# Values' accumulator bank joins the maxima's ring of PSUM banks; the four parts are added in SBUF

**Profiler page.** The page is one execution under the profiler, slowest core; times in us unless marked ns, Lnnn a source line. Parts: engine busy times, 40 slices in busy tenths (PEclk is TensorE's granted clock), DMA queues, the critical chain, the costliest instruction groups (busy, mean ns, idle before and its releaser), DMA issues. The chain is left out here.

```text
span 1693.3 us, 24518 instructions
## 1 busy us (share of the span) xinstructions
PE 1571.1 (93%) x8240; PEld 1157.2 (68%) x8240; DVE 1055.8 (62%) x1917; ACT 748.4 (44%) x1168; POOL 481.4 (28%) x474
## 2 busy tenths in 40 slices
PE   6987789999968978999999979899999999999998
PEld 5776689999956754333333346678888888888886
DVE  5877733222238978999999945655555557454446
ACT  5654323333225435777777753443333332323232
POOL 1120023323226862122211023242233233333332
PEclk8999789999988988999999989999999999999999
DMA  8995326654245765555555421452333345422221
GB/s 278 340 342 212 106 82 229 240 200 158 81 172 171 252 182 146 123 127 127 129 124 129 105 66 80 168 180 86 128 99 118 127 177 204 163 93 70 72 69 50
DMA packets 127896, 254.17 MB, mean 150 GB/s; under 512 B 49232, under 2 KB 63184, under 8 KB 119072
## 3 DMA queue, kind: packets, MB, share of 16 engines
q1 hardware_dynamic: 121536, 232.16, 42.9%
q0 software_dynamic: 6240, 20.45, 3.7%
HBM read 284.02 MB, written 102.63 MB: 228 GB/s over the span
## 5 line engine op out<-in xcount | busy, mean ns | idle before, releaser
L1356 DVE TENSOR_REDUCE early_top<-r_ring 128x1 f32<-128x512 f32 x480 | 300.1, 680 | 24.2 <-PE r_ring L1365 20.8
L2094 ACT ACTIVATE r_probs<-r_st 128x1024 f32<-128x1024 f32 x256 | 247.7, 1022 | 72.9 <-PE r_st L2032 71.9
L48 PE MATMUL f_bank<-late_xnT,late_weights 128*128 128x512 f32 x1056 | 252.5, 392 | 0.0
L48 PEld LDWEIGHTS f_bank<-late_xnT,late_weights 128*128 128x128 f32 x1056 | 196.7, 188 | 41.0 <-issue 0.7
L2864 DVE TENSOR_TENSOR attn_rows<-attn_rows,f_bank 128x512 f32<-128x512 f32 x132 | 90.8, 688 | 193.9 <-PE f_bank L48 130.8
L48 PE MATMUL m_bank<-w_place,m_xT 128*128 x936 | 168.4, 329 | 3.0 <-DVE m_xT L1247 3.0
L48 PEld LDWEIGHTS m_bank<-w_place,m_xT 128*128 128x128 f32 x936 | 153.6, 190 | 6.8 <-issue 3.6
L2858 ACT ACTIVATE attn_rows<-f_bank 128x512 f32<-128x512 f32 x132 | 78.9, 598 | 178.9 <-PE f_bank L56 124.4
L1365 PEld LDWEIGHTS r_ring<-early_slots 48*128 48x128 f32 x352 | 59.0, 184 | 128.9 <-DVE early_top L1356 123.9
L3069 POOL TENSOR_TENSOR wout_split<-attn_rows,wout_split 128x512 fp32r<-128x512 f32 x66 | 85.6, 1297 | 187.0 <-ACT wout_split L3045 187.0
L1365 PE MATMUL r_ring<-early_slots 48*128 48x512 f32 x352 | 130.6, 448 | 6.6 <-DVE early_top L1356 0.3
(11 more groups left out here) (342 smaller groups left out, 2730.5 us busy)
## 6 DMA issues: line engine op xcount, KB each, us to landing
w_place<-expert_split SPq DMA_DIRECT2D x72, 1408.0 KB
w_place<-expert_split SPq DMA_DIRECT2D x36, 1024.0 KB
late_w_dram<-late_weights SPq DMA_DIRECT2D x11, 1920.0 KB, 6.3
expert_split<-w_place SPq DMA_DIRECT2D x10, 1408.0 KB, 9.0
w_place<-expert_split SPq DMA_DIRECT2D x36, 384.0 KB
late_weights<-late_w_dram SPq DMA_DIRECT2D x11, 1024.0 KB, 5.1
late_weights<-late_w_dram SPq DMA_DIRECT2D x11, 896.0 KB, 4.8
early_slots<-y_rows SPq DMA_DIRECT2D x16, 512.0 KB, 6.5
```

Source lines behind the costliest of these rows:

```text
L48: last = nc.tensor.matmul(out, l, r, start=(i == 0), stop=(i == len(passes) - 1))
L1356: return nc.vector.tensor_reduce(self.top[g % 2][:, q, h:h + 1], bank[:], AXIS_X, ALU.max, negate=True)
L2094: nc.scalar.activation(probs[k][:, 2 * pair:2 * pair + 2, :], st_ps[pair][:], ACT.Exp, scale=SCALE).then_inc(exp_done, 1)
```

**Starting point.**

| what | value |
|---|---|
| median of 3 runs (lowest to highest) | 1695.37 us (1694.77 to 1697.47) |
| the profiled execution's own time, and its span | 1694.99 us, 1693.3 us |
| busy, share of the span: PE / DVE / ACT / POOL | 93% / 62% / 44% / 28% |
| maxima reductions, DVE, x480 | 300.1 us busy, 680 ns each, 24.2 us idle before them |
| exponentials, ACT, x256 | 247.7 us busy, 1022 ns each, 72.9 us idle before them |
| values' matmuls, PE, x1024 | 135.6 us busy |
| first and last exponential of the stage | start at 646.0 and 988.2 us |

**Computes.**

```python
scale = 1.0 / np.sqrt(HEAD_DIM)                       # 4 batches, 32 heads of 16, 512 queries, 512 keys
logits = jnp.einsum('bqhd,bkhd->bhqk', q, k) * scale
w = jax.nn.softmax(logits, axis=-1)
attn = jnp.einsum('bhqk,bkhd->bqhd', w, v)
return attn.reshape(b, n, N_HEADS * HEAD_DIM) @ Wout + bout
```

**Modification.** The values' bank becomes the fourth bank of the ring, which now has five uses a quarter: maxima of heads 0, 1 and 2, the values, the maxima of head 3. Each quarter's value product starts afresh, ScalarE copies it to SBUF after the next quarter's two exponentials, the first quarter's into the output tile and the other three into two buffers in turn, and GpSimd adds those three to the output tile. The output tile is stored when the third addition is done. To make room, the rows of reciprocals have one buffer in place of two, and the bias lies in a part of the attention rows that is not yet used. SyncE sends the shift ahead of the store of the output, and the reciprocals are taken a quarter later.

```diff
-        rinv_rows = [sb(f"rinv_rows{i}", [P, S]) for i in range(2)]
-        bout = sb("bout", [P, D])
+        parts = [sb(f"parts{i}", [P, S]) for i in range(2)]
+        rinv_rows = sb("rinv_rows", [P, S])
+        bout = wout.rows[:, TILES - 1, :]
         st_ps = [ps(f"st{i}", [P, 2, S]) for i in range(2)]
-        out_ps = ps("out", [P, S])
-
-        ring_ps = [ps(f"ring{i}", [P, S]) for i in range(3)]
+        ring_ps = [ps(f"ring{i}", [P, S]) for i in range(4)]
+        QUARTER = GROUP + 1
 
         def ring(g, q, h):
 
-            return ring_ps[((g - early.AHEAD) * KT * GROUP + q * GROUP + h) % 3]
+            c = (g - early.AHEAD) * KT + q
+            return ring_ps[(QUARTER * c + (0, 1, 2, 4)[h]) % 4]
+
+        def values_bank(c):
+
+            return ring_ps[(QUARTER * (c + 1) + 3) % 4]
...
+            def add_part(g, k):
+                n = (KT - 1) * g + k - 1
+                pool.wait_ge(part_copied, g * KT + k + 1)
+                wait_count(pool, part_added, n)
+                nc.gpsimd.tensor_tensor(outT[g % 2][:], outT[g % 2][:], parts[n % 2][:], ALU.add).then_inc(part_added, 1)
+
             for g in range(GROUPS):
+                if g:
+                    if g - 1 + AHEAD < GROUPS:
+                        split_shift(g - 1 + AHEAD)
+                    add_part(g - 1, 2)
                 if g < TILES:
-                    nc.gpsimd.tensor_tensor(x[:, g, :], x[:, g, :], bout[:], ALU.add)
+                    nc.gpsimd.tensor_tensor(x[:, g, :], x[:, g, :], bout, ALU.add)
                 elif g < TILES + DK:
                     split_weight(g - TILES)
+                if g:
+                    add_part(g - 1, 3)
                 if g >= 4 and g % 2 == 0:
                     scale((g - 4) // 2)
-                if g + AHEAD < GROUPS:
-                    split_shift(g + AHEAD)
+                add_part(g, 1)
+            add_part(GROUPS - 1, 2)
+            add_part(GROUPS - 1, 3)
             scale(PAIRS - 2)
             scale(PAIRS - 1)
...
             def store_out(g):
-                sp.wait_ge(out_copied, g + 1)
+                sp.wait_ge(part_added, (KT - 1) * (g + 1))
...
                     early.store_shift(sp, g + 1)
+                    early.send_shift(sp, g + 1, (g + 1) % RING)
                 if g:
                     store_out(g - 1)
-                if g + 1 < GROUPS:
-                    early.send_shift(sp, g + 1, (g + 1) % RING)
...
-                    wait_count(pe, max_read, (g - AHEAD) * KT * GROUP + q * GROUP + h - 2)
+                    c = (g - AHEAD) * KT + q
+                    if h < 2:
+                        wait_count(pe, max_read, (c - 1) * GROUP + h + 2)
+                    elif h == 2:
+                        wait_count(pe, part_copied, c - 1)
+                    else:
+                        pe.wait_ge(max_read, c * GROUP + 1)
                     early.maximum(nc, g, s, q, h, ring(g, q, h)).then_inc(max_ready, 1)
 
             def values(g, k):
 
 
-                pe.wait_ge(exp_done, (g * KT + k) * 2 + 2)
-                if k == 0:
-
-                    pe.wait_ge(out_clear, 1)
-                    wait_count(pe, out_copied, g)
+                c = g * KT + k
+                pe.wait_ge(exp_done, 2 * c + 2)
+                pe.wait_ge(max_read, GROUP * min(c + 1, (GROUPS - AHEAD) * KT))
+                wait_count(pe, part_copied, c - 3)
                 for h in range(GROUP):
-                    last = nc.tensor.matmul(out_ps[h * PAD:h * PAD + VCOLS, :], v[:, k, g, h * VCOLS:(h + 1) * VCOLS],
-                                            probs[k][:, h, :], start=(k == 0), stop=(k == KT - 1))
-                if k == KT - 1:
-                    last.then_inc(out_ready, 1)
+                    last = nc.tensor.matmul(values_bank(c)[h * PAD:h * PAD + VCOLS, :], v[:, k, g, h * VCOLS:(h + 1) * VCOLS],
+                                            probs[k][:, h, :], start=True, stop=True)
+                last.then_inc(part_ready, 1)
...
-            def copy_out(g):
-                act.wait_ge(out_ready, g + 1)
-                wait_count(act, out_stored[g % 2], DMA * (g // 2))
-                nc.scalar.activation(outT[g % 2][:], out_ps[:], ACT.Copy).then_inc(out_copied, 1)
+            def copy_part(c):
+                g, k = c // KT, c % KT
+                n = (KT - 1) * g + k - 1
+                act.wait_ge(part_ready, c + 1)
+                if k == 0:
+                    wait_count(act, out_stored[g % 2], DMA * (g // 2))
+                else:
+                    wait_count(act, part_added, n - 1)
+                to = outT[g % 2] if k == 0 else parts[n % 2]
+                nc.scalar.activation(to[:], values_bank(c)[:], ACT.Copy).then_inc(part_copied, 1)
...
             for g in range(GROUPS):
-                exponentials(g, 0, 0)
-                exponentials(g, 0, 1)
-                if g:
-                    copy_out(g - 1)
-                for k in range(1, KT):
+                for k in range(KT):
                     exponentials(g, k, 0)
                     exponentials(g, k, 1)
-            copy_out(GROUPS - 1)
+                    if g or k:
+                        copy_part(g * KT + k - 1)
+            copy_part(GROUPS * KT - 1)
...
-                    if q == 1 and g >= 3 and g % 2:
+                    if q == 2 and g >= 3 and g % 2:
                         reciprocals((g - 3) // 2)
```

More of the change, by code:

```diff
@@ L1894, in phase_rope_attention1 @@
         rinv = [sb(f"rinv{i}", [P, PAD]) for i in range(2)]
-        rinv_rows = [sb(f"rinv_rows{i}", [P, S]) for i in range(2)]
-        bout = sb("bout", [P, D])
+        parts = [sb(f"parts{i}", [P, S]) for i in range(2)]
+        rinv_rows = sb("rinv_rows", [P, S])
+        bout = wout.rows[:, TILES - 1, :]
         st_ps = [ps(f"st{i}", [P, 2, S]) for i in range(2)]
-        out_ps = ps("out", [P, S])
-        ring_ps = [ps(f"ring{i}", [P, S]) for i in range(3)]
+        ring_ps = [ps(f"ring{i}", [P, S]) for i in range(4)]
+        QUARTER = GROUP + 1
         def ring(g, q, h):
-            return ring_ps[((g - early.AHEAD) * KT * GROUP + q * GROUP + h) % 3]
+            c = (g - early.AHEAD) * KT + q
+            return ring_ps[(QUARTER * c + (0, 1, 2, 4)[h]) % 4]
+        def values_bank(c):
+            return ring_ps[(QUARTER * (c + 1) + 3) % 4]
         slot_set = [sem(f"slot_set{s}") for s in range(RING)]
         shift_in, SHIFTS, AHEAD = early.shift_in, early.SHIFTS, early.AHEAD
-        bout_in, out_clear = sem("bout_in"), sem("out_clear")
+        bout_in = sem("bout_in")
         max_ready, max_read = sem("max_ready"), sem("max_read")
@@ L1911, in phase_rope_attention1 @@
         scores_ready, exp_done = sem("scores_ready"), sem("exp_done")
-        out_ready, out_copied = sem("out_ready"), sem("out_copied")
+        part_ready, part_copied, part_added = sem("part_ready"), sem("part_copied"), sem("part_added")
         rinv_made, out_done = sem("rinv_made"), sem("out_done")
@@ L1935, in scale @@
                 pool.wait_ge(rinv_in[i % 2], DMA * (i // 2 + 1))
-                nc.gpsimd.tensor_tensor(raw_rows(i), raw_rows(i), rinv_rows[i % 2][:], ALU.mult).then_inc(out_done, 1)
+                nc.gpsimd.tensor_tensor(raw_rows(i), raw_rows(i), rinv_rows[:], ALU.mult).then_inc(out_done, 1)
             def split_shift(g):
@@ L1984, in fetch_rinv @@
                 sp.wait_ge(rinv_stored[i % 2], DMA * (i // 2 + 1))
-                wait_count(sp, out_done, i - 1)
-                sp.dma_start(rinv_rows[i % 2][:], rinv_dram[i].rearrange("(h c) n -> h (c n)", c=HD).unsqueeze(1)
+                wait_count(sp, out_done, i)
+                sp.dma_start(rinv_rows[:], rinv_dram[i].rearrange("(h c) n -> h (c n)", c=HD).unsqueeze(1)
                              .to_broadcast([2 * GROUP, HD, S])).then_inc(rinv_in[i % 2], DMA)
             sp.dma_start(wout.raw, io["L1_xattn_Wout"].rearrange("(k p) n -> p k n", p=P)).then_inc(wout.loaded, DMA)
-            sp.dma_start(bout[:], io["L1_xattn_bout"].rearrange("(a n) -> a n", a=1).to_broadcast([P, D])).then_inc(bout_in, DMA)
+            sp.dma_start(bout, io["L1_xattn_bout"].rearrange("(a n) -> a n", a=1).to_broadcast([P, D])).then_inc(bout_in, DMA)
             sp.wait_ge(slot_set[3], 2)
@@ L2044, in maxima @@
                         pe.wait_ge(kqv_in[s], (g // RING + 1) * LOADS * DMA)
-                    wait_count(pe, max_read, (g - AHEAD) * KT * GROUP + q * GROUP + h - 2)
+                    c = (g - AHEAD) * KT + q
[5 more added lines that the diff above has]
+                        pe.wait_ge(max_read, c * GROUP + 1)
                     early.maximum(nc, g, s, q, h, ring(g, q, h)).then_inc(max_ready, 1)
             def values(g, k):
-                pe.wait_ge(exp_done, (g * KT + k) * 2 + 2)
-                if k == 0:
-                    pe.wait_ge(out_clear, 1)
-                    wait_count(pe, out_copied, g)
+                c = g * KT + k
+                pe.wait_ge(exp_done, 2 * c + 2)
```

(16 more changed lines are left out.)

**Effect.** New time over old: 1.0111, so slower.

The kernel became slower: 1714.93 us (1711.66 to 1719.89, median of 4 runs) against 1696.42 us, a ratio of 1.0111 with a 95% interval of 1.0087 to 1.0135. The profiled execution took 1713.32 us with a span of 1711.6 us, 18.3 us more than the 1693.3 us of before. All of it lies in the changed stage: its first exponential starts at 643.4 us and its last at 1004.8 us, 361.4 us apart, where it was 342.2 us (646.0 to 988.2).

A forecast was written before the change was run, and what follows sets the result against it. A loop through the banks was taken to bound the second attention's quarter, and VectorE's work after the change. Gain 13 - 2.9 - 1.3, about 9 us, gives 1686 us, between 1680 and 1696 in 8 cases of 10.

The forecast's parts named there:

- The loop of the quarter: Second attention: third maxima product waits for the previous quarter's fourth reduction; four banks take out 0.42 us, 2.68 to 2.26 us.
- 2.57 us a quarter: Second attention, quarter after the change: VectorE's busy 2.52 us plus some loss around the shift's transposes, instead of 2.68 us.
- no engine was full: Second attention before the change: no engine is full, a loop sets the quarter's 2.68 us.
- So 120 quarters give 120 x 0.11 = 13 us: Second attention: the 120 quarters with maxima each get 0.11 us shorter, a gain of 13 us.
- The costs at the end: Eight quarters without maxima: six more copies cost 2.9 us; one addition after the last copy costs 1.3 us.
- The forecast's strongest way to a slower kernel: Third product waits for ScalarE's copy, queued behind exponentials and GpSimd: quarter 2.72 us, 1704 us; slower by over 0.2%: 0.14.
- ScalarE kept up: Second attention: ScalarE can follow, with exponentials and a copy taking 1.90 + 0.48 = 2.38 us a quarter.

**Why the prediction was wrong.**

The forecast was 1686 us, a gain of about 9 us; the kernel took 1714.93 us, 18.5 us more than before.

The main cause is a side line of the diff that the forecast did not price: SyncE sends the shift before it stores the output. Sending waits until the shift's store has landed, 4.27 us after its issue in the mean (2.26 to 6.26 us), so the output is stored that much later; the fetch of a finished pair, which waits for that store, is later in turn; the eight loads of the next queries and keys queue behind the fetch, and the next group's shift behind the loads. With this swap alone undone, the changed kernel took 1683.44 us against 1694.27 us of the kernel before; with the swap alone put into the kernel before, that took 1709.98 us. TensorE's waits for the shift were 35.4 us with the change and 3.0 us before; with the swap undone they were 13.8 us. The same gain came with the swap left in and the fetch moved behind the next loads: 1683.73 us.

- The loop of the quarter (the third maxima product waits for the reduction of the previous quarter's fourth) was read rightly, and the fourth bank removed it. The size was off: the forecast was 2.57 us a quarter, from VectorE's busy share with some loss added; an undisturbed group takes 9.66 us, 2.41 us a quarter, since sixteen reductions that run back to back take 9.63 us, 0.60 us each, and not 0.62 us. That no engine was full held, although TensorE reads 31.12 of 32 us busy in the kernel before: the same products went through in 9.66 us a group.
- The step that failed is "So 120 quarters give 120 x 0.11 = 13 us". It took the quarter as the only thing that sets the pace. A group has a second loop: the shift goes from VectorE's transpose through a store, a landing, a load and another landing to the scores of the next group. That loop had never been timed, either as it stood or as the diff reorders it. Thirty groups each 1.1 us shorter (9.66 us in place of 10.76 us) would have given 33 us; 32.4 us more of waits for the shift took them back. With the loads cut to an eighth of their rows no such wait was left, and from the first to the last exponential it took 310.4 us, 31.8 us less than in the kernel before.
- A wait costs more than its length. After a wait of 3.53 us the granted clock read 0.50 for six microseconds and the values' product took 1.91 us instead of 1.05 us; in all the clock was at that lower level for 47.8 us of the stage, against 6.8 us before. The sum shows how much: 33 us gained, 32.4 us waited and 3.9 us at the stage's end leave +3.3 us, but the span grew by 18.3 us. The remaining 15 us are a difference and not a measurement; that they lie where the clock is down or the engines fill up again is argued, not shown.
- The costs at the end were about right: forecast 2.9 us for the eight quarters without maxima and 1.3 us for the last addition, measured 2.0 and 1.9 us more than before.
- The forecast's strongest way to a slower kernel, ScalarE's copy standing behind GpSimd, was not the one. With the additions cut to 32 of 512 columns the changed kernel took 1714.63 us in one run, and TensorE waited 35.5 us for the shift, as long as with the full additions. With the swap undone, though, SyncE waits 14.4 us for the additions before it can store the output; whether that costs time no run shows. ScalarE kept up, though with little to spare: in the kernel with the short loads, where no wait for the shift is left, it is busy 99.45 of 100 us, and VectorE 100.00.
- Behind the swap stand the loads, by their data and by their issue. With each load cut to an eighth of its rows and SyncE's order left as changed, the kernel took 1662.22 us against 1697.80 us of the kernel before on that chip, one run each; the shift's store took 2.15 us to sending in place of 4.27 us, and no group waited. How much of this is the data and how much the shorter issue was not separated. For the data the changed kernel's own packets speak: a shift's store issued right behind eight loads took 5.16 us, and its first packet started 3.55 us after the issue, behind 208 packets of the size of the loads' rows; the stores of the last two groups, which have no loads ahead, took 1.97 and 2.36 us, and their first packets started after 1.2 us. The Trainium skill says in "DMA: Bandwidth & Descriptors", section "Queues, rings and completion order", that each DMA engine consumes descriptors in ring order. The trace agrees in the order in which these packets start.

That the kernel with the swap undone came to nearly the forecast's time is partly luck: its ring gained more than forecast, and 13.8 us of waits for the shift and some lowered clock (23.9 us of its stage) took part of it back.

**What to carry to other kernels.**

Before a loop is shortened, time every loop that closes once per round, the ones over DMA too, and ask what slack each has at the new pace. A reordering of issues on an in-order queue has to be priced by following each blocking wait to the issues behind it: here putting the urgent transfer first made the next urgent transfer late. Try such a side line by itself, as it may outweigh the change that it came with.

**What was not expected of the hardware.**

- A small store (16 KB) took 1.97 and 2.36 us until SyncE went on where no loads were ahead of it, 2.15 us in the mean behind loads of an eighth of the rows, and 5.16 us, elsewhere up to 6.26 us, right behind eight loads of 64 and 128 KB. Nearly all of the difference lies ahead of its first packet (1.2 us after the issue, against 3.55 us), next to none behind its last one (0.4 to 0.7 us).
- The clock fell to its lower level after a single wait of 3.53 us in a stage where TensorE otherwise hardly rests, and read 0.93 over a whole hundred microseconds (800 to 900 us) that held five waits of 1.83 to 3.16 us; it was 1.00 before the change. It also fell after a wait of 1.30 us (ended at 780.64 us), and not after one of 1.37 us (ended at 733.96 us).
